# Causal attention: the rows of the row maximum ahead of the q and k loads in the DMA queue, and scores 60 tiles behind the maxima

**Trace summary.** The page is one execution under the profiler, slowest core; times in us unless marked ns, Lnnn a source line. Parts: engine busy times, 40 slices in busy tenths (PEclk is TensorE's granted clock), DMA queues, the critical chain, the costliest instruction groups (busy, mean ns, idle before and its releaser), DMA issues. The chain is left out here.

```text
span 2816.6 us, 46431 instructions
## 1 busy us (share of the span) xinstructions
PE 2338.9 (83%) x15864; PEld 1699.2 (60%) x15864; DVE 1806.4 (64%) x3075; ACT 1385.3 (49%) x2650; POOL 645.9 (23%) x952
## 2 busy tenths in 40 slices
PE   6688888888888888568754888599999999999999
PEld 5543333333333333257642647489898989898988
DVE  5476776777776776277754555545667666766665
ACT  3326666666666667335431111234566556655632
POOL 0001111122112112267754172450000000000071
PEclk9768998898898899578876997699999999999999
DMA  4544344455345443200002004132555555555541
GB/s 169 163 60 69 58 68 72 70 83 86 63 76 97 67 66 68 95 0 0 0 7 30 0 0 178 63 141 81 195 180 169 186 195 179 172 185 195 171 150 49
DMA packets 168261, 278.60 MB, mean 99 GB/s; under 512 B 18814, under 2 KB 100152, under 8 KB 161864
## 3 DMA queue, kind: packets, MB, share of 16 engines
q1 hardware_dynamic: 151384, 249.98, 35.0%
q0 software_dynamic: 6144, 16.79, 1.9%
q10 hardware_dynamic: 10608, 10.23, 1.1%
HBM read 207.42 MB, written 62.65 MB: 96 GB/s over the span
## 5 line engine op out<-in xcount | busy, mean ns | idle before, releaser
L681 DVE TENSOR_REDUCE maxes<-ps_m 128x1 f32<-128x512 f32 (+3 forms) x1280 | 703.5, 603 | 247.6 <-PE ps_m L761 167.5
L718 ACT ACTIVATE probs<-ps_s 128x512 f32<-128x512 f32 (+3 forms) x1280 | 600.7, 536 | 345.0 <-PE ps_s L779 343.3
L753 PE MATMUL ps_m<-k_stack,q_stack 64*128 64x512 f32 (+3 forms) x1280 | 530.8, 479 | 80.4 <-DVE maxes L681 45.7
L779 PE MATMUL ps_s<-q_stack,k_stack 64*128 64x512 f32 (+3 forms) x1280 | 499.9, 468 | 74.9 <-DMA q_stack<-ml 73.9
L753 PEld LDWEIGHTS ps_m<-k_stack,q_stack 64*128 64x128 f32 x1280 | 250.3, 209 | 437.5 <-DVE maxes L681 391.4
L796 PE MATMUL ps_o<-probs,v_stack 128*32 128x512 f32 (+3 forms) x2560 | 332.6, 596 | 1.0 <-POOL probs L662 0.8
L662 POOL TENSOR_SCALAR_AFFINE_SELECT probs<-probs 128x128 f32<-128x128 f32 x512 | 146.6, 294 | 725.9 <-ACT probs L718 714.5
L779 PEld LDWEIGHTS ps_s<-q_stack,k_stack 64*128 64x128 f32 x1280 | 242.0, 208 | 112.8 <-DMA q_stack<-ml 83.3
L145 PE MATMUL ex_ps_y<-moe_dnh,moe_hh 128*128 128x256 f32 x880 | 257.8, 293 | 48.7 <-DVE moe_hl L2047 48.4
L2163 ACT ACTIVATE moe_silu<-ex_ps_g 128x512 f32<-128x512 f32 (+1 forms) x259 | 137.4, 531 | 296.0 <-PE ex_ps_u L147 179.3
L2038 POOL DMA_INDIRECT v<-slots_out,slot x64 | 66.1, 1033 | 811.8 <-DMA slots_out<-moe_y 792.6
(11 more groups left out here) (246 smaller groups left out, 4712.8 us busy)
## 6 DMA issues: line engine op xcount, KB each, us to landing
moe_up<-in_w_up SPq DMA_DIRECT2D x123, 512.0 KB, 5.7
moe_dn<-in_w_down SPq DMA_DIRECT2D x41, 896.0 KB
q_stack<-q_k_hi SPq DMA_DIRECT2D x128, 128.0 KB, 3.8
k_stack<-q_k_hi SPq DMA_DIRECT2D x128, 128.0 KB, 5.4
moe_up<-in_w_up SPq DMA_DIRECT2D x41, 362.0 KB, 4.0
slots_in<-moe_zero SPq DMA_DIRECT2D x39, 256.0 KB, 2.1
moe_rows<-slots_in SPq DMA_DIRECT2D x39, 256.0 KB, 6.6
slots_out<-moe_y ACTq DMA_DIRECT2D x39, 256.0 KB, 4.3
```

The source lines that it names most:

```text
L681: dve.reduce_max(maxes[:, n % 2, i, c:c + 1], ps_m[:, m % BANKS, 0:w], AX.X).then_inc(max_used, 1)
L718: act.activation(probs[:, t % (2 * TPC), q0:], ps_s[:, t % BANKS, q0:], ACT.Exp, scale=SCALE)\
L753: mm = pe.matmul(ps_m[:, m % BANKS, 0:w], q_st[n % 2][0:ROWS, i * P:(i + 1) * P], k_st[n % 2][0:ROWS, c * CT:c * CT + w], start=True, stop ...
L779: pe.matmul(ps_s[:, t % BANKS, q0:], k_st[n % 2][ROWS:P, kt * P:(kt + 1) * P], q_st[n % 2][ROWS:P, c * CT + q0:(c + 1) * CT], start=True, ...
```

**Old kernel.**

- time, median of 3 runs: 2823.37 us (2818.43 to 2824.71)
- profiled execution, its own time: 2818.33 us
- span of its trace: 2816.6 us
- busy: PE, PEld: 2338.9 us (83%), 1699.2 us (60%)
- busy: DVE, ACT, POOL: 1806.4 us (64%), 1385.3 us (49%), 645.9 us (23%)
- maxima, VectorE line 681, x1280: 703.5 us busy, 603 ns each
- exponentials, ScalarE line 718, x1280: 600.7 us busy, 536 ns each
- TensorE in 500 to 700 us: 173.0 us busy, granted clock 0.90
- VectorE, ScalarE in 500 to 700 us: 147.91 us, 130.74 us busy

**Reference program.**

```python
xn = _layernorm(x)
qkv = (xn @ qkv_w + qkv_b).reshape(b, s, 3, h, hd)
q, k, v = (qkv[:, :, 0], qkv[:, :, 1], qkv[:, :, 2])
logits = jnp.einsum('bqhd,bkhd->bhqk', q, k)
causal_mask = jnp.triu(jnp.ones((s, s), bool), 1)
logits = jnp.where(causal_mask, -jnp.inf, logits) * scale
att = jax.nn.softmax(logits, axis=-1)
out = jnp.einsum('bhqk,bkhd->bqhd', att, v).reshape(b, s, d)
x = x + out @ out_w + out_b
```

**Change tried.** The two DMAs of the maxima go from behind the loads of the next head's first-pass rows (and behind the store of o_sb's second half) to the front of each round of SyncE's program, and the high row is sent when the high part is there, in place of when both are. The scores lag the maxima by 60 tiles in place of 52. The instruction of ScalarE that makes the high part stays tied to the same step of TensorE (TURN_BEFORE, tile 4 of the maxima), which is score tile 24 in place of 32; VectorE makes the low part after tile 5 of the maxima in place of tile 3.

```diff
-CHUNK_AFTER, TURN_BEFORE, LOW_AFTER = 0, 4, 3
-LAG = NT + 12
+CHUNK_AFTER, TURN_BEFORE, LOW_AFTER = 0, 4, 5
+AHEAD = 20
+LAG = NT + AHEAD
...
                 for n in range(1, HEADS + 2):
+                    if n <= HEADS:
+                        for r, part, ready in ((MROW, mh, m_hi), (MROW + 1, ml, m_lo)):
+                            sp.wait_ge(ready, n + START)
+                            sp.dma_start(q_st[(n - 1) % 2][ROWS + r:ROWS + r + 1, :].bitcast(F32)
+                                         .rearrange("o (t p) -> o t p", p=P), part[:, :].bitcast(F32))\
+                              .then_inc(mrow_in, 16)
                     if n + 1 < HEADS:
                         sp.wait_ge(max_ps, n * NT + START)
                         load_stacks(sp, n + 1, 0, a_in[(n + 1) % 2])
                     if n >= 2:
                         sp.wait_ge(o_copied, (n - 2) * 2 + 1 + START)
                         sp.dma_start(g.o_dump[n - 2, 1, ROWS:P, :], o_sb[ROWS:P, 1, :]).then_inc(dumped[1], 16)
-                    if n <= HEADS:
-                        sp.wait_ge(m_lo, n + START)
-                        for r, part in ((MROW, mh), (MROW + 1, ml)):
-                            sp.dma_start(q_st[(n - 1) % 2][ROWS + r:ROWS + r + 1, :].bitcast(F32)
-                                         .rearrange("o (t p) -> o t p", p=P), part[:, :].bitcast(F32))\
-                              .then_inc(mrow_in, 16)
                     if 2 <= n < HEADS:
                         sp.wait_ge(s_ps, (n - 1) * NT + START)
                         load_stacks(sp, n, ROWS, b_in[n % 2])
...
-                        if s == NT - 12 + TURN_BEFORE and n + 1 < HEADS:
+                        if s == NT - AHEAD + TURN_BEFORE and n + 1 < HEADS:
                             high(n + 1)
```

**Effect.** Change in run time: -4.6%.

| | before | after |
|---|---|---|
| time, median | 2820.9 us (4 runs, 2806.15 to 2824.71) | 2689.74 us (4 runs, 2679.62 to 2698.23) |
| ratio, 95% interval | | 0.9543 (0.9489 to 0.9597) |
| span of the trace | 2816.6 us | 2694.6 us |
| last score tile begins | 1157.1 us | 1037.3 us |
| a head, from low part to low part, mean of 29 | 30.58 us | 26.31 us |

The kernel is 131 us faster by the medians, and 122 us by the two traces. The loop of the attention holds nearly all of it: the last score begins 119.8 us sooner, and a head takes 4.27 us less (the low part of the maxima is made once a head, 32 times; the second begins at 206.52 us before and 205.80 us after, the thirty-first at 1093.33 and 968.89).

A forecast was written before the change was run, and what follows sets the result against it. TensorE, VectorE and ScalarE were taken to go in step, VectorE setting the pace in wide tiles, with one TensorE stop a head. The sum -74 - 12 + 5 - 5, about -86 us, gave 2737 us, range 2700 to 2780.

The forecast's parts named there:

- The wait goes: TensorE's stop for row ml at the first score tile: eight more tiles, 5.0 us, exceed the longest wait of 3.2.
- The wait is worth what TensorE waited: Once a head at the first score tile: 30 waits, 2.5 us each, 73.9 in all, so about -74 us.
- VectorE's wait for the high part: 19.8 us in all, in the same stretch of the attention loop as TensorE's stop; counted as nothing.
- The half clock behind the stop: Four maxima take 3.49 us in place of 2.71; half the heads spared one group, 15 x 0.8, about -12 us.
- The longer lag: Eight tiles of maxima alone at the start, eight of scores at the end, eight joint ones out: about +5 us.
- The new pairing of wide scores with narrow maxima: In the attention loop: evens VectorE's load but leaves ScalarE less slack; taken as -5 us.
- The way to slower: TensorE at half clock throughout: 34.9 us a head, 5 above some 29.9, time about 2980 us; chance of slower 0.06.

**Why the prediction was right in kind and too small.**

The main cause of the measured gain is one stop a head. Before, TensorE stood at the first score tile until the low row of the maximum had landed behind six loads in the same queue; VectorE stood with it, and TensorE then worked at half clock for about 7 us. With the wait left out and nothing else changed the kernel took 2677.75 us (one run) against 2819.17, and a head 25.67 us against 30.58. With the queue order alone, lag as before, it took 2678.34 us.

The forecast was 2737 us, a gain of 86, in a range of 2700 to 2780; measured were 2689.74 us, a gain of 131 and below the range. It had the mechanism, a stop and a slow clock behind it, but two terms of its sum were too small and one had the wrong sign. Its steps:

- *The wait goes, as eight more tiles are longer than it.* Right in what comes of it. TensorE waited 73.9 us in 30 stops before; after, the row is not in the list of waits. But the low part is also made two tiles later, so the row gains six tiles: 3.7 us by 0.62 us a tile, still above the longest wait of 3.2.
- *The wait is worth what TensorE waited, 2.5 us a head, 74 us.* Too small. The engine that sets the pace is VectorE, and ahead of the first wide tile it stood 3.16 us in one head, 3.24 as a mean of 29; with the wait left out it did not stand there at all. With ten matmuls that nobody needs put into the wait, the stop stays and the clock does not fall: a head then took 28.81 us, so the stop is worth 3.14 us a head (28.81 - 25.67), 94 us in 30. The 3.16 stood among the prediction's rows, and the sum took the 2.5 beside it.
- *VectorE's wait for the high part, 19.8 us, counts for nothing.* Right: with the queue order alone 19.7 us of it are still there, and that kernel is no slower than the full change.
- *The half clock behind the stop is worth 12 us (half of the heads, one group of four maxima, 0.8 us).* This is the step that failed most. In the loop before, the mean granted clock is 0.88, 24% of the time at half clock, 7 us a head, and the clock was at half behind every one of 29 stops, not behind half of them. The slow stretch also holds more than one group: in one head before, the first seven wide maxima took 6.15 us until the next group began, and 4.50 in a head with the wait filled. With the wait filled the mean clock was 0.99 and a head took 1.77 us less, 53 us in 30 heads; the median time fell by 47 us (2819.17 to 2772.52).
- *The longer lag costs 5 us at the two ends.* About right: from the last low part to the last score tile the kernel after takes 42.3 us (994.98 to 1037.3), and the one with the wait left out, at the old lag, 39.2 (976.31 to 1015.5), 3 us less.
- *The new pairing of wide scores with narrow maxima gives back 5 us.* Wrong in sign, and no row stood behind the term. With a full clock and no wait in both, a head takes 26.31 us at lag 60 and 25.67 at lag 52: 0.64 us more, 19 us in 30 heads. The longer lag was not needed at all.
- *The way to slower: without pauses TensorE is held at half clock, 34.9 us a head against 29.9.* The opposite came: the pauses were what brought the clock down, and without them its mean from 200 to 1000 us is 1.00. The 29.9 was also too low: a head took 30.58 us before.

The sum by what was measured: -94 - 53 + 19 + 3 = -125 us, against -122 between the two traces and -131 between the medians.

Where they go is seen in VectorE's waits, 200 to 960 us. First the kernel after, then the one with the queue order alone (lag 52), whose head is 0.51 us shorter (25.80 us):

```profile
DVE maxes L682 <- PE ps_m L762: 86.0, 142, 1.2
...
DVE maxes L682 <- PE ps_m L754: 25.4, 115, 0.2
```

```profile
DVE maxes L681 <- PE ps_m L761: 41.0, 65, 1.0
DVE maxes L681 <- PE ps_m L753: 39.0, 176, 0.2
```

At lag 60 VectorE waits 86.0 us for masked tiles of the maxima (the narrow ones and the first four wide ones of a head), and 41.0 at lag 52: TensorE now makes 512-wide scores and their products with v between the narrow ones, and VectorE, which is quick there (0.29 us for a 128-wide tile), stands. The wide maxima beside narrow scores give back some of it (12 of them ran in 7.27 us without a break), but not as much. Whether it is the pairing alone, or also the instructions of ScalarE and VectorE that moved with it, was not tried apart. Between the two medians, 2678.34 us for the queue order alone and 2689.74 for the full change, the intervals of the ratios overlap (0.9485 to 0.9519, 0.9489 to 0.9597); the traces show the difference in nearly every head.

The Trainium skill gives a price for time at half clock (TensorE: Matmul & The Clock Gate, "Terms"): about that time, multiplied by the share of the clock that is lost. By it the 7 us of a head would cost 3.5 us, an estimate. Measured were 1.77 us, about half of that. A part of the half clock fell into the stop itself (a mean of 0.81 from 698 to 700 us of the trace before, while all engines stood), where it costs nothing; what the rest is was not tried. The same page of the Trainium skill ("Part 1: The HAM clock gate") describes this gate by two states, half rate and full rate; the granted clocks of 0.50 and 1.00 in the windows agree.

**What to carry to other kernels.**

A short stop that comes once a round can cost more than its wait shows: price it by the idle time of the engine that sets the pace, and add the slow clock behind it, read from the granted clock in windows of a few microseconds (here 2.5 us of wait were 4.9 us of time). A small transfer that others wait for belongs ahead of large loads in its queue; here that alone brought the whole gain (2678.34 us against 2819.17), and with the longer lag beside it a head took half a microsecond more. To tell a wait from the clock behind it, fill the wait with work that nobody needs.

**What was not expected of the hardware.**

- In the head traced from 690 to 724 us before, TensorE stood for 2.33 us, and the granted clock went to 0.50 and was back only at about 706 us, 6 us after the work had begun again; behind all 29 stops from 212 to 1069 us it was at half. With ten matmuls put into such a wait, 2.32 us of work, it stayed at 1.00. With the stops gone, its mean over 200 to 1000 us rose from 0.88 to 1.00.
- A row of 8 KB took 4.7 us from issue to landing behind six loads of 128 KB, and 1.9 us ahead of them or once they were through.
